# One-core cross-attention and expert kernel: maxima and attention output in PSUM, residual scaled in the expert stage, statistics and query norm reordered

### What does this kernel compute?

```python
def attention(memory, query, b, seq_len):          # per batch: memory 128 x 256, query 128 x 128
    k, v = split(memory, 2, axis=2)
    Q = heads(query, 16) * 8 ** -0.5
    logits = einsum('bhqd,bhkd->bhqk', Q, heads(k, 16)) + b
    logits = logits + -1e12 * (1 - (arange(128) < seq_len))
    return merge(einsum('bhqk,bhkd->bhqd', softmax(logits), heads(v, 16)))

def ffn(x):                                        # x: 2048 tokens x 128
    xn = x * rsqrt(mean(x * x) + 1e-5) * norm_scale
    vals, idx = top_k(xn @ wg + bg, 4)
    gates = scatter(softmax(vals), idx)            # 16 gates a token, 4 of them not zero
    h = einsum('th,ehd->etd', xn, w1) + b1
    a, c = minimum(h[..., ::2], 7), clip(h[..., 1::2], -7, 7)
    y = einsum('eti,eih->eth', a * sigmoid(1.702 * a) * (c + 1), w2) + b2
    return x + einsum('eth,te->th', y, gates)

x = x + tanh(g_xattn) * attention(ctx, layernorm(x), b, seq_len)
x = x + tanh(g_ffn) * ffn(layernorm(x))
```

### What was edited?

The running maxima (`mx`) become 16 columns of PSUM bank 5, beside the transposed queries. The normalised attention output (`att`) is written back over the weighted values in bank 6, and the residual sum that was in `x1s` is written straight into `res`, one slice a batch, so that the ring of two slots and its wait fall away. The scaling of the residual leaves the attention step: GpSimd forms the factors for 4 batches at once at expert 4 of each group, and ScalarE scales one batch at each of experts 12 to 15. Moments and scales of the queries have a column for each batch; GpSimd takes the query scales for two batches at once. VectorE takes the query statistics five batches ahead, after the shift rows, and the query norm stands between the copy of the transposed queries and the reciprocal. Not shown are the declarations of tiles and semaphores and the changed arguments of calls.

```diff
         p_q2T = bank[5][:, :].bitcast(F16)
+        p_mx = bank[5][:, S * NB // 2:S * NB // 2 + H]
-            def query_scale(b, par):
-                pool.wait_ge(var1_ready, b + 1)
-                nc.gpsimd.tensor_tensor(rs1[par][:, 1:2], rs1[par][:, 0:1], neg_half[:, 0:1], ALU.pow).then_inc(rs1_ready, 1)
-            def norms(b, par):
+            def query_scales(pair):
+                r = slice(2 * pair, 2 * pair + 2)
+                pool.wait_ge(var1_ready, pair + 1)
+                nc.gpsimd.tensor_tensor(rs1[:, 1, r], rs1[:, 0, r], neg_half[:, 0:2], ALU.pow).then_inc(rs1_ready, 1)
+            def norms(b):
                 pool.wait_ge(var2_ready, b + 1)
-                nc.gpsimd.tensor_tensor(rs2[par][:, :], v2[par][:, :], neg_half[:, :], ALU.pow).then_inc(rs2_ready, 1)
-            def rescaling(b, par):
-                count = value(pool, b + 1)
-                pool.wait_ge(tg_ready, 1)
-                pool.wait_ge(rs2_ready, count)
-                nc.gpsimd.tensor_scalar(rescale[par][:, 0:1], rs2[par][:, 0:1], tg[:, 1:2], 1.0, ALU.mult, ALU.add)
-                nc.gpsimd.tensor_scalar(rescale[par][:, 1:2], mv2[par][:, 0:1], rs2[par][:, 0:1], neg_tg[:, :],
-                                        ALU.mult, ALU.mult).then_inc(rescale_ready, 1)
+                nc.gpsimd.tensor_tensor(rs2[:, 1, b:b + 1], rs2[:, 0, b:b + 1], neg_half[:, 0:1], ALU.pow).then_inc(rs2_ready, 1)
+            def rescaling(n):
+                r = slice(GROUP * n, GROUP * n + GROUP)
+                steps = 3 * n
+                nc.gpsimd.tensor_scalar(ln2[:, 0, r], mv2[:, r, 1], EPS, None, ALU.add).then_inc(ln2_step, 1)
+                pool.wait_ge(ln2_step, steps + 1)
+                nc.gpsimd.tensor_tensor(ln2[:, 1, r], ln2[:, 0, r], neg_half[:, :], ALU.pow).then_inc(ln2_step, 1)
+                pool.wait_ge(ln2_step, steps + 2)
+                nc.gpsimd.tensor_scalar(rescale[:, 0, r], ln2[:, 1, r], tg[:, 1:2], 1.0, ALU.mult, ALU.add)
+                nc.gpsimd.tensor_tensor(rescale[:, 2, r], ln2[:, 1, r], mv2[:, r, 0], ALU.mult).then_inc(ln2_step, 1)
+                pool.wait_ge(ln2_step, steps + 3)
+                nc.gpsimd.tensor_scalar(rescale[:, 1, r], rescale[:, 2, r], neg_tg[:, :], None, ALU.mult).then_inc(rescale_ready, 1)
             def query_lo(b, par):
             def step(b, half, par, exists):
                 if exists(-2):
-                    norms(b - 2, par)
+                    norms(b - 2)
                 for i in range(NB):
                     if exists(0):
                         weights_lo(b, par, i)
                     if i == 0 and exists(2):
                         query_lo(b + 2, par)
-                    if i == 1 and exists(-2):
-                        rescaling(b - 2, par)
                     if i == 2 and exists(-3):
                         tokens_lo(b - 3, 1 - par)
-                    if i == 2 and exists(3):
-                        query_scale(b + 3, 1 - par)
+                    if e == 4:
+                        if first:
+                            pool.wait_ge(tg_ready, 1)
+                            pool.wait_ge(mv2_ready, B)
+                        rescaling(n)
-            def residual(b, par):
-                act.wait_ge(rescale_ready, b + 1)
-                nc.scalar.activation(res[:, at(b)], x1s[par][:, :], ACT.Identity, scale=rescale[par][:, 0:1],
-                                     bias=rescale[par][:, 1:2]).then_inc(res_ready, 1)
+            def residual(b):
+                act.wait_ge(rescale_ready, b // GROUP + 1)
+                nc.scalar.activation(res[:, at(b)], res[:, at(b)], ACT.Identity, scale=rescale[:, 0, b:b + 1],
+                                     bias=rescale[:, 1, b:b + 1]).then_inc(res_ready, 1)
             def exponentials(part):
                     if i == 1 and exists(-3):
                         tokens(b - 3, 1 - par)
-                    if i == 3 and exists(-2):
-                        residual(b - 2, par)
                 if at_step(b, B):
+                    if E - GROUP <= e:
+                        if e == E - GROUP and first:
+                            act.wait_ge(xn_ready, B)
+                        residual(n * GROUP + e - (E - GROUP))
             def tail(n):
                 hidden_hi(n, E - 1)
-                nc.vector.bn_aggr(mv1[par][:, :], st1[par][:, :]).then_inc(mv1_ready, 1)
-            def query_variance(b, par):
-                dve.wait_ge(mv1_ready, b + 1)
-                nc.vector.tensor_scalar(rs1[par][:, 0:1], mv1[par][:, 1:2], EPS, float(DH), ALU.add, ALU.mult).then_inc(var1_ready, 1)
+                nc.vector.bn_aggr(mv1[:, b, :], st1[par][:, :]).then_inc(mv1_ready, 1)
+            def query_variances(pair):
+                r = slice(2 * pair, 2 * pair + 2)
+                dve.wait_ge(mv1_ready, r.stop)
+                nc.vector.tensor_scalar(rs1[:, 0, r], mv1[:, r, 1], EPS, float(DH), ALU.add, ALU.mult).then_inc(var1_ready, 1)
                                         vst[par][:, :, 0, 0:DH], ALU.subtract).then_inc(v_ready, 1)
             def normalise(b, par):
-                dve.wait_ge(rs1_ready, b + 1)
+                dve.wait_ge(rs1_ready, b // 2 + 1)
                 if not early(b, 2):
                     dve.wait_ge(q_ready, b - 1)
-                nc.vector.tensor_scalar(qf[par][:, :], xall[:, at(b)], mv1[par][:, 0:1], rs1[par][:, 1:2],
+                nc.vector.tensor_scalar(qf[par][:, :], xall[:, at(b)], mv1[:, b, 0:1], rs1[:, 1, b:b + 1],
                                         ALU.subtract, ALU.mult).then_inc(qf_ready, 1)
             def maxima(b, par, i):
                 dve.wait_ge(max_done, NB * b + i + 1)
-                nc.vector.tensor_reduce(mx[par][:, max_row(i):H:NB], p_max[i % 2][:, :].rearrange("p (j s) -> p j s", s=S),
+                nc.vector.tensor_reduce(p_mx[:, max_row(i):H:NB], p_max[i % 2][:, :].rearrange("p (j s) -> p j s", s=S),
                                         AX_X, ALU.max).then_inc(max_read, 1)
             def shift_rows(b, par):
                 dve.wait_ge(max_read, NB * b + NB)
                 dve.wait_ge(kqT_done, b + 1)
-                nc.vector.tensor_scalar(qst[par][:, :, 27], mx[par][:, :], -1.0 / MAX_STEP, None, ALU.mult).then_inc(mhi_ready, 1)
+                nc.vector.tensor_scalar(qst[par][:, :, 27], p_mx, -1.0 / MAX_STEP, None, ALU.mult).then_inc(mhi_ready, 1)
                 dve.wait_ge(mhi_ready, b + 1)
-                nc.vector.scalar_tensor_tensor(qst[par][:, :, 28], qst[par][:, :, 27], -MAX_STEP, mx[par][:, :],
+                nc.vector.scalar_tensor_tensor(qst[par][:, :, 28], qst[par][:, :, 27], -MAX_STEP, p_mx,
                                                ALU.mult, ALU.subtract).then_inc(q2_ready, 1)
             def attention(b, par):
                 dve.wait_ge(rden_ready, b + 1)
-                nc.vector.tensor_tensor(att[par][:, :, :], p_pv[:, :, 0:DH],
+                nc.vector.tensor_tensor(p_pv[:, :, 0:DH], p_pv[:, :, 0:DH],
                                         rden[par][:, :].unsqueeze(2).to_broadcast([S, H, DH]), ALU.mult).then_inc(att_ready, 1)
             def add_attention(b, par):
                 dve.wait_ge(att_ready, b + 1)
-                if not early(b, 2):
-                    dve.wait_ge(res_ready, b - 1)
-                nc.vector.scalar_tensor_tensor(x1s[par][:, :], att[par][:, :, :].rearrange("p h d -> p (h d)"), tg[:, 0:1],
-                                               xall[:, at(b)], ALU.mult, ALU.add).then_inc(x1_ready, 1)
+                nc.vector.scalar_tensor_tensor(heads(res[:, at(b)]), p_pv[:, :, 0:DH], tg[:, 0:1],
+                                               heads(xall[:, at(b)]), ALU.mult, ALU.add).then_inc(x1_ready, 1)
             def token_statistics(b, par):
                 dve.wait_ge(x1_ready, b + 1)
             def token_moments(b, par):
                 count = value(dve, b + 1)
                 dve.wait_ge(mv2_ready, b + 1)
-                nc.vector.scalar_tensor_tensor(v2[par][:, :], var_scale[:, :], mv2[par][:, 1:2], var_shift[:, :], ALU.mult,
-                                               ALU.add).then_inc(var2_ready, 1)
+                nc.vector.tensor_scalar(rs2[:, 0, b:b + 1], mv2[:, b, 1:2], 1.0 + EPS, EPS * EPS, ALU.mult,
+                                        ALU.add).then_inc(var2_ready, 1)
                 if not early(b, 2):
                     dve.wait_ge(xnT_done, b - 1)
-                nc.vector.tensor_scalar(xn[par][:, :], x1s[par][:, :], mv2[par][:, 0:1], rs2[par][:, 1:2],
+                nc.vector.tensor_scalar(xn[par][:, :], res[:, at(b)], mv2[:, b, 0:1], rs2[:, 1, b:b + 1],
                                         ALU.subtract, ALU.mult).then_inc(xn_ready, 1)
                 maxima(0, 0, i)
                 if i == 1:
                     statistics(2, 1, 0)
+                    statistics(3, 1, 1)
                 if i == 2:
                     moments(2, 0)
+                    moments(3, 1)
```

(74 more changed lines are left out.)

### Where does the old version spend its time?

One profiled execution on the slowest core, in us unless ns is written; L12 is line 12 of the kernel. 1 busy time (PEld: TensorE's weight loads), 2 busy tenths in 40 slices (PEclk: granted clock), 3 DMA queues, 4 the chain that ended last, 5 costly groups with the idle time before them and its releaser, 6 DMA issues.

```text
span 304.1 us, 6443 instructions
## 1 busy us (share of the span) xinstructions
PE 241.3 (79%) x2202; PEld 139.2 (46%) x2202; DVE 265.4 (87%) x664; ACT 209.9 (69%) x426; POOL 208.1 (68%) x252
## 2 busy tenths in 40 slices
PE   0557767777776777663689999999999999999992
PEld 0336555555555555452433434444444444444440
DVE  5678888898889998988699999989998999989990
ACT  3478889999898998862688885646565565555641
POOL 2988889999998999885637876544545545454551
PEclk9999999999999999999999999999999999999997
DMA  3559500000000000000000000001000000001001
GB/s 83 158 156 287 157 3 1 3 2 2 0 2 4 2 0 2 2 4 0 0 0 4 0 0 2 0 0 37 2 0 0 9 28 0 0 3 34 0 3 34
DMA packets 10448, 7.81 MB, mean 26 GB/s; under 512 B 1664, under 2 KB 9904, under 8 KB 10416
## 3 DMA queue, kind: packets, MB, share of 16 engines
q1 hardware_dynamic: 9840, 7.39, 8.5%
q10 hardware_dynamic: 576, 0.01, 0.1%
HBM read 6.35 MB, written 1.05 MB: 24 GB/s over the span
## 4 chain that ended last, share of the span: by engine, by line
PE 43%; DVE 41%; issue 10%; POOL 4%; DMA 1%; ACT 1%; POOLq 0%; DVEq 0%
PE bank L960 11%; PE bank L962 10%; DVE mx L573 10%; PE bank L961 10%; PE bank L983 3%; DVE bank L800 3%; DVE x1s L600 3%; DVE xn L627 3%; PE bank L854 3%; DVE gated L804 3%; DVE att L592 2%; DVE qst L582 1%; POOL sel L334 1%; DVE rden L588 1%; DVE kst L566 1%
## 5 line engine op out<-in xcount | busy, mean ns | idle before, releaser
L366 POOL TENSOR_TENSOR hidl<-hid,hidh 128x512 f16<-128x512 f32 x64 | 74.1, 1158 | 65.7 <-ACT hidh L494 65.7
L310 POOL TENSOR_TENSOR probl<-prob,probh 128x512 f16<-128x512 f32 x64 | 75.5, 1183 | 1.7 <-ACT prob L412 1.7
L508 ACT ACTIVATE silu<-bank,b1a 128x512 f32<-128x512 f32 x64 | 43.7, 683 | 40.4 <-PE bank L962 40.1
L800 DVE TENSOR_SCALAR bank<-bank,b1b 128x512 f32<-128x512 f32 x64 | 48.3, 754 | 6.0 <-PE bank L962 3.7
L960 PE MATMUL bank<-xh,w1h 128*128 128x512 f16 x128 | 49.4, 386 | 1.8 <-DVE hid L809 1.5
L961 PE MATMUL bank<-xh,w1l 128*128 128x512 f16 x128 | 49.3, 385 | 0.0
L962 PE MATMUL bank<-xl,w1h 128*128 128x512 f16 x128 | 49.3, 385 | 0.0
L494 ACT ACTIVATE hidh<-hid 128x512 f16<-128x512 f32 x64 | 40.2, 629 | 12.0 <-DVE hid L809 11.1
L412 ACT ACTIVATE probh<-bank 128x512 f16<-128x512 f32 x64 | 38.7, 605 | 11.7 <-PE bank L865 11.6
L809 DVE SCALAR_TENSOR_TENSOR hid<-bank,gated 128x512 f32<-128x512 f32 x64 | 44.2, 691 | 2.2
L573 DVE TENSOR_REDUCE mx<-bank 128x4 f32<-128x512 f32 x64 | 43.0, 679 | 1.8 <-PE bank L844 1.7
(11 more groups left out here) (124 smaller groups left out, 522.1 us busy)
## 6 DMA issues: line engine op xcount, KB each, us to landing
call<-in_ctx_dram SPq DMA_DIRECT2D x16, 128.0 KB, 2.1
w1f<-in_L_ffn_w_dram SPq DMA_DIRECT2D x1, 2048.0 KB, 10.0
xall<-in_x_dram SPq DMA_DIRECT2D x16, 64.0 KB, 2.1
out_dram<-outb SPq DMA_DIRECT2D x4, 256.0 KB, 2.3
b2r<-in_L_ffn_b_dram SPq DMA_DIRECT2D x2, 8.0 KB, 2.9
len_i<-in_itok_Bx_dram ACTq DMA_DIRECT2D x1, 8.0 KB, 3.1
kb<-in_L_xattn_b_dram ACTq DMA_DIRECT2D x1, 0.5 KB, 3.0
gx<-in_g_xattn_dram ACTq DMA_DIRECT2D x1, 0.5 KB, 4.0
```

The lines of the kernel that those rows point to most:

```text
L310: nc.gpsimd.tensor_tensor(probl[par][:, i, :, :], prob[par][:, i, :, :], probh[par][:, i, :, :], ALU.subtract).then_inc(lo_ready, 1)
L366: nc.gpsimd.tensor_tensor(hidl[e % HID_SLOTS][:, :], hid[e % 2][:, :], hidh[e % HID_SLOTS][:, :], ALU.subtract).then_inc(hidl_ready, 1)
L800: nc.vector.tensor_scalar(p_hb[par][:, :], p_hb[par][:, :], b1b[:, e:e + 1], W_SCALE * (1.0 - LIMIT), ALU.add, ALU.max).then_inc(lin_ready, 1)
```

### What were the times without the change?

| what | before |
|---|---|
| measured time, median of 3 (lowest to highest) | 306.23 us (306.05 to 306.36) |
| the profiled execution: its time, its span | 305.87 us, 304.1 us |
| granted TensorE clock, mean | 0.995 of full speed |
| busy, whole span: PE / VectorE / ScalarE / GpSimd | 241.3 / 265.4 / 209.9 / 208.1 us |
| busy, 60 to 100 us (attention stage) | 28.91 / 35.71 / 35.64 / 36.80 us |
| busy, 160 to 200 us (expert stage) | 39.29 / 38.71 / 30.12 / 27.29 us |
| busy, 200 to 300 us (expert stage) | 97.59 / 89.60 / 55.74 / 51.70 us |

### Faster or slower?

New time over old: 1.0206, so slower.

The changed kernel took 312.47 us, median of 4 runs (312.3 to 312.69), against 306.17 us (306.05 to 306.36) for the kernel before: a ratio of 1.0206, 95% interval 1.0188 to 1.0223. The profiled execution took 312.3 us with a span of 310.5 us, at a mean granted clock of 0.998.

The account below looks back on a forecast made before the run. VectorE was taken to pace the attention stage, partly by waiting for GpSimd inside instructions. Terms 4.2 + 6.3 - 2 - 2.4 + 3 = 9.1 us gave about 297 us, range 291.5 to 302 us.

Parts of the forecast that it names:

- the query norm: Attention step, VectorE: the 801 ns norm stays between SBUF tiles and goes on waiting for GpSimd; 2 us taken back.
- a gain of 3 us: Fewer small operations on VectorE, GpSimd and ScalarE, and the residual out of the last attention steps: about 3 us gained.
- The residual add: Attention step, VectorE: with an operand in PSUM the add falls from 556 to about 291 ns, 4.2 us over 16 batches.
- The filled gaps: VectorE's idle time before query copy and reciprocal: statistics and query norm moved in fill about two thirds, gaining 6.3 us.
- PSUM writes: Attention step: five writes a batch into PSUM and reading the maxima there may cost 0.15 us a batch, 2.4 us.
- The rival that the forecast named: Attention step: query norm waits out a subtract every batch, PSUM writes lengthen maxima; 17.6 us cost, about 310 us; slower 0.06.
- The drain and the expert stage: Last attention steps without the residual, with fewer small operations: about 3 us gained; 16 scalings on idle ScalarE cost nothing.

### Why the prediction of 297 us was wrong

**The main cause.** The kernel became slower because GpSimd's power of the token variance was cut from two columns to one, from 0.70 to 0.54 us. GpSimd's next instruction, a subtract of 1.16 us that forms the low part of the softmax weights, thereby starts 0.02 us ahead of VectorE's instruction for the low part of the keys (128 x 128, two inputs in SBUF), where it had started 0.12 us behind. It holds that instruction from 0.34 to 1.28 us in 12 of the 16 batches, in a stage in which VectorE is the pacemaker; the second norm, pushed back by it into the following subtract, goes from 0.58 to 0.96 us. With that power alone put back to two columns the changed kernel took 303.89 us instead of 312.47; with the low part of the keys moved ahead of the first maxima it took 302.7 us; and the kernel before, with the one-column power and one small GpSimd instruction more, took 325.18 us instead of 306.26. The three runs move the start order of the same two instructions in three ways and agree. The size is clean in the first two alone, as about half of the 1.67 us a batch in the third are holds of two later small VectorE instructions, the shift rows, most of which, by an estimate from its timelines, the added instruction brought.

**The step that failed.** The prediction read correctly that VectorE waits inside its instructions for GpSimd, and that an operand in PSUM avoids the wait. It then took the sum of holds as a cost that goes away with one instruction, and named only the query norm as one that goes on waiting, at 2 us. It did not ask which other instructions have all their inputs in SBUF and where their starts fall against the subtracts once both engines' lists are shortened. The low part of the keys, with a median of 0.344 us in the kernel before, was in no term of the sum: put at nothing, it cost 0.94 us in each of 12 batches, 11 us, and the second norm behind it another 0.38 us. It stood 0.12 us from being held, and a smaller operation on GpSimd, of the kind that the forecast counted as part of a gain of 3 us, is what pushed it over.

**Period of a batch, term by term**, by the timelines of VectorE, before against changed, in us: low part of the keys 0.34 to 1.28, +0.94; second norm 0.58 to 0.96, +0.38; low part of the values 0.29 to 0.28 and 0.70 in turn, +0.20; query norm 0.85 to 0.33, -0.52; idle ahead of the query copy and the reciprocal 0.42 + 0.20 to none, -0.62; each variance now follows its statistics directly, 0.39 and 0.40 us from start to start where 0.20 and 0.21 led to the next instruction, +0.38. The sum is +0.76; smaller and fewer variance operations (-0.13 from start to start) and other small differences bring it to the measured 8.31 - 7.69 = +0.62, of which twelve make 7.4 us, against 7.2 us measured over the twelve repeated steps.

**The residual add, forecast at 4.2 us.** This was an average read as if it were every instruction. The mean of 556 ns before came from a few: the median of the 16 adds was 352 ns, and from 45 to 120 us only one was held (1.33 us); most of the rest of the excess lay in the last batches. Its duration in a steady batch was 0.35 us before and after. All 16 adds together did shed 3.6 us (9.2 to 5.6), 1.9 us of it in three adds behind the thirteenth reciprocal. Putting the operand back into SBUF cost 2.5 us in the changed kernel (314.98 against 312.47), because the new schedule lays every other add inside a subtract; that is a value that the new order creates, not one that the kernel before was paying.

**The filled gaps, forecast at 6.3 us.** The sum scaled both gaps by 16/11; the 2.2 us ahead of the reciprocal belong to 14 batches and not 11, and with 16/14 for them the term is 5.8 us. The idle 0.62 us a batch did go. But in the kernel with the keys freed (the power back on two columns) the period fell only from 7.69 to a mean of 7.61 us: the gap was given back by the low part of the values, held to 0.63 us where it took 0.29, and by the 0.38 us that variances now wait behind their statistics. The query norm there takes 1.23 and 0.33 us in turn, 0.78 on average, against 0.85. So even without the main cause the change was worth 2.4 us (303.89 against 306.26), or 3.6 with the keys moved instead (302.7), and not 9.1.

**PSUM writes, forecast as a cost of 2.4 us.** The wrong sign for the maxima. They cost about 7 ns on each of the maxima (679 to 686) and about 20 ns on the first shift row (206 to 227), 0.05 us a batch, and with the maxima back in SBUF the changed kernel took 320.57 us, 8.1 us more, since a shift row, 0.23 us with its operand in PSUM, then took 1.10 us in 9 of the 16 batches, until a subtract ended.

**The rival that the forecast named**, about 310 us, had the query norm wait out a subtract ahead of the reciprocal in every batch, and PSUM writes lengthen the maxima. The time was near, by luck: the query norm did the opposite, 334 ns on average from 45 to 150 us, and the hold came at the keys. The mechanism named was right, the instruction was not.

**The drain and the expert stage, forecast at 3 us and at nothing.** The stretch between the thirteenth reciprocal and the first expert product shrank by 2.8 us, with the scaling of the residual gone from it and the three held adds too; no run separates the two. The start of the kernel lost 1.2 us and the stretch up to the first output of the expert stage 0.8 us, and the cause of both is open. The later groups kept a spacing of 35.6 us between outputs, so that the scalings cost nothing there, as forecast.

### What carries over to other kernels?

Where VectorE is the pacemaker and GpSimd works beside it on SBUF, list every VectorE instruction whose tensor inputs all lie in SBUF (the statistics apart, which were never held here), with its start and the start of the nearest GpSimd instruction: the distance between the two starts decides whether it is held, and the end of the GpSimd instruction how long. Take a lead of a few hundredths of a microsecond for none: 0.03 us was too little here, 0.08 us was enough. A change that shortens a small GpSimd instruction or moves a VectorE one shifts all of these distances, so judge it from the timeline, with medians and not means, and place such instructions where GpSimd waits for VectorE, or give them a PSUM operand, as the residual add and the shift rows have it here. Two easy probes show whether a loss is of this sort: lengthen the small GpSimd instruction, or exchange the held one with its neighbour.

### What did the runs show of the hardware?

- A hold lasts until the GpSimd instruction has ended, however little the held instruction reads. A shift row of 128 x 16 took 0.92 to 1.10 us for 0.20 to 0.23 while the subtract ran, and at 15.41 us of the changed kernel a query variance of 128 x 2 took 2.00 us, until GpSimd's select over a tile of 128 x 2048 had ended.
- The recorded starts give the boundary to a few hundredths of a microsecond only. Every low part of the keys that started level with a subtract or up to 0.03 us behind took 1.27 to 1.30 us, and a residual add 0.03 us ahead of one was held as well (1.33 us for 0.35); 0.08 to 0.10 us ahead, the low part of the values took 0.29 us in the kernel before, and 0.12 and 0.13 us ahead, the keys took 0.34 or 0.35 us every time. Recorded in the same hundredth as a subtract, at 30.03 us of the changed kernel with the keys moved ahead of the first maxima, the low part of the values ran free (0.28 us) and the subtract took 1.27 us.
- It works in both directions but costs GpSimd little where VectorE's instruction is short: a subtract that started 0.12 us behind VectorE's keys took 1.23 us for 1.16, and the power 0.68 us for 0.54 when it started 0.06 us behind them.
- Held were `tensor_scalar` from SBUF alone, and `tensor_tensor` and `scalar_tensor_tensor` with two SBUF tensors. With one tensor in PSUM the same residual add took 351 to 352 ns in all 16 batches. The statistics, one SBUF tensor each, averaged 284 and 295 ns.
- GpSimd's power took 0.54 us for one column and 0.70 us for two, so that one column more or less moves everything behind it by 0.16 us.
